# A sandwich layer's last block: its steps and the fed-in items of other blocks set to other ticks

### What does this kernel compute?

```python
x = x + _layernorm(attn(_layernorm(x)))        # 16 heads of width 8, two score matrices, causal
x = x + _layernorm(ffn(_layernorm(x)))         # 8 experts (hidden 341 -> 352), top 2, and a shared one (192)

# attn, per head
attn = softmax(mask(q k1' * SCALE)) - sigmoid(lambda) * softmax(mask(q k2' * SCALE))
attn = attn / maximum(sum(abs(attn), -1), 1e-6)
out = (attn @ v).reshape(T, 128) @ Wo.T

# ffn: all experts are computed, comb is zero for those that are not in a row's top 2
scores = softmax(xt @ gate_w.T); topk_w, topk_i = top_k(scores, 2)
y = sum_e comb[:, e:e+1] * ((silu(xt @ w1[e]) * (xt @ w3[e])) @ w2[e]) + swiglu(x, sw1, sw2, sw3)
```

### Which lines change?

Only numbers of the tick tables change.

- The third block's routing starts 12 ticks after its last values (position 4) where it started after 8, that is at tick 66 where it was 62.
- The second block's output steps come 14 ticks later (`OUT_LATER`).
- `room`: ticks 62 to 68 and 70 take no item, tick 69 takes one, ticks 71 to 77 one each, later ones two. Before, ticks 62 and 63 took one each, ticks 64 to 71 none, later ones two. So the third block's 13 items stand in ticks 61, 69, 71 to 77 (one each), 78 and 79 (two each), where they stood in 61, 62, 63 (one each) and 72 to 76 (two each); the last block's stand in 80 to 86, where they stood in 77 to 83.
- The last block's chain: some steps move by a tick or a position (its second norm's transpose from the sixth tick after the last values to the seventh), and its items start after 8 ticks where it was 7.
- The combination of head 61 goes from POOL to DVE (`POOL_LAST`).

```diff
@@ -96,7 +96,7 @@
     last_values = [H * b + H - 1 + LAG_V for b in range(NJ)]
     HOPS_FIRST = dict(attT=(1, 1), onT=(3, 0), wo=(4, 1), n2T=(8, 1), logits=(10, 0))
     HOPS_NEXT = dict(attT=(1, 1), onT=(2, 1), wo=(3, 1), n2T=(6, 1), logits=(7, 1))
-    HOPS_LAST = dict(attT=(1, 1), onT=(2, 1), wo=(3, 1), n2T=(6, 1), logits=(7, 1))
+    HOPS_LAST = dict(attT=(1, 1), onT=(2, 1), wo=(3, 1), n2T=(7, 1), logits=(8, 1))
 
 
     POSITIONS, ROUTE_STEPS = 5, 9
@@ -104,35 +104,39 @@
                        x1=(6, 4), x1_stats=(7, 1), x1_var=(7, 3), n2=(8, 2), n2T=(9, 2), logits=(10, 4))
     STEPS_NEXT = dict(den=(0, 3), rden=(1, 1), on=(2, 1), onT=(3, 0), att_stats=(3, 4), att_var=(4, 3), att=(5, 0),
                        x1=(5, 1), x1_stats=(5, 1), x1_var=(5, 2), n2=(6, 1), n2T=(7, 0), logits=(8, 1))
-    STEPS_LAST = dict(den=(0, 3), rden=(1, 1), on=(2, 1), onT=(3, 0), att_stats=(3, 4), att_var=(4, 3), att=(5, 0),
-                       x1=(5, 1), x1_stats=(5, 1), x1_var=(5, 2), n2=(6, 1), n2T=(7, 0), logits=(8, 1))
+    STEPS_LAST = dict(den=(0, 3), rden=(1, 0), on=(2, 1), onT=(3, 1), att_stats=(4, 1), att_var=(4, 2), att=(5, 1),
+                      x1=(5, 1), x1_stats=(5, 1), x1_var=(5, 2), n2=(7, 0), n2T=(8, 1), logits=(9, 1))
+    STEPS_THIRD = dict(STEPS_NEXT)
     HOPS = [HOPS_FIRST] * (NJ - 2) + [HOPS_NEXT, HOPS_LAST]
-    STEPS = [STEPS_FIRST] * (NJ - 2) + [STEPS_NEXT, STEPS_LAST]
+    STEPS = [STEPS_FIRST] * (NJ - 2) + [STEPS_THIRD, STEPS_LAST]
 
     ROUTE_FIRST = (12, 0)
-    ROUTE_NEXT = (8, 4)
-    ROUTE_LAST = (8, 4)
-    for steps, (tick, position) in ((STEPS_FIRST, ROUTE_FIRST), (STEPS_NEXT, ROUTE_NEXT), (STEPS_LAST, ROUTE_LAST)):
+    ROUTE_THIRD = (12, 4)
+    ROUTE_LAST = (9, 4)
+    for steps, (tick, position) in ((STEPS_FIRST, ROUTE_FIRST), (STEPS_THIRD, ROUTE_THIRD), (STEPS_LAST, ROUTE_LAST)):
         steps.update({k: divmod(tick * POSITIONS + position + k, POSITIONS) for k in range(ROUTE_STEPS)})
 
-    FFN_START = (10, 10, 7, 7)
-    STD_ATT = (6, 6, 5, 5)
-    STD_X1 = (8, 8, 6, 6)
+    FFN_START = (10, 10, 7, 8)
+    STD_ATT = (6, 6, 5, 4)
+    STD_X1 = (8, 8, 6, 5)
     OSB = (1, 1, 1, 1)
-    GATE_EXP = (11, 11, 8, 8)
+    GATE_EXP = (11, 11, 8, 9)
     STD_OUT = 5
 
     OUT_STEPS = dict(out_stats=(3, 0), out_var=(3, 3), out=(4, 4), sum=(4, 4))
 
     DOWN_LAG = 2
+    OUT_LATER = (0, 14, 0, 0)
 
 
     WARM_UP, KEEP_UP, KEEP_TICK = 12, 2, 2
 
 
-    EARLY, FLUSH_ROOM = 0, 0
-
-    ABS_LAST, POOL_LAST = 2, 2
+
+
+    EARLY, DRAIN, CHAIN = 2, (-1,), 7
+
+    ABS_LAST, POOL_LAST = 2, 3
 
 
     ABS_2, ABS_3 = (1, 1, 1, 1), (1, 1, 1, 1)
@@ -154,7 +158,8 @@
 
     def room(t):
 
-        return 1 if t < HEADS - EARLY else FLUSH_ROOM if HEADS <= t <= last_values[-1] + 1 else 2
+        since = t - last_values[-1]
+        return 1 if t < HEADS - EARLY or since in DRAIN else 0 if since < 1 else 1 if since <= CHAIN else 2
 
     tick = 0
     for b in range(NJ):
@@ -181,7 +186,7 @@
 
     def finished(tick, offset):
 
-        ends = [down_tick[b, len(batches[b]) - 1] for b in range(NJ)]
+        ends = [down_tick[b, len(batches[b]) - 1] + OUT_LATER[b] for b in range(NJ)]
         return ends.index(tick - offset) if tick - offset in ends else None
 
     def span(t):
```

### What did one profiled run look like?

How to read it: one execution, slowest core, us unless ns; L and a number is a source line. 1 busy time by engine, 2 the same in 40 slices (tenths; PEclk the granted TensorE clock), 3 DMA queues, 4 the chain that set the end, 5 groups by cost and what they waited for, 6 DMA issues and landing times.

```text
span 204.4 us, 5450 instructions; the slowest of 8 cores (197.6 to 204.4 us)
## 1 busy us (share of the span) xinstructions
PE 167.8 (82%) x1400; PEld 130.5 (64%) x1400; DVE 159.9 (78%) x447; ACT 133.8 (65%) x444; POOL 102.4 (50%) x199
## 2 busy tenths in 40 slices
PE   6686776398499699899799698998994899999980
PEld 2243343165277478678488486677793699999970
DVE  2478689959877997789889989799996248769762
ACT  4178789858557585999998778997986222232210
POOL 6325003833775466647888878748884003122101
PEclk9998899859658999999999999999999699899998
DMA  4846324999992000000000000000000000000000
GB/s 116 266 120 159 73 76 105 195 262 146 172 223 51 0 5 2 5 0 3 2 2 3 0 13 6 2 3 0 0 3 3 16 0 0 3 2 2 3 13 13
DMA packets 14602, 10.55 MB, mean 52 GB/s; under 512 B 1068, under 2 KB 14444, under 8 KB 14572
## 3 DMA queue, kind: packets, MB, share of 16 engines
q1 hardware_dynamic: 14156, 10.07, 21.5%
q10 hardware_dynamic: 416, 0.14, 0.3%
HBM read 8.76 MB, written 1.44 MB: 50 GB/s over the span
## 4 chain that ended last, share of the span: by engine, by line
PE 48%; DVE 14%; issue 13%; SPq 9%; ACT 7%; DMA 5%; POOL 3%; DVEq 1%; POOLq 0%; ACTq 0%
PE H L1018 12%; PE S L930 6%; PE S L1018 5%; PE OB L1064 5%; PE YB L1086 4%; PE XB L1038 4%; SPq L400 4%; SPq L405 4%; DVE nm L708 4%; PE OB L1086 3%; ACT ex L560 3%; DMA k_stack<-k_parts 3%; PE S L1086 2%; DMA xin<-x 2%; PE S L956 1%
## 5 line engine op out<-in xcount | busy, mean ns | idle before, releaser
L560 ACT ACTIVATE ex<-S,nm 128x128 f32<-128x128 f32 (+3 forms) x128 | 67.1, 539 | 15.5 <-DVE nm L708 14.9
L708 DVE TENSOR_REDUCE nm<-S 128x1 f32<-128x384 f32 (+3 forms) x88 | 54.6, 633 | 8.9 <-PE S L956 8.7
L930 PE MATMUL S<-k_stack,q_stack 72*128 72x256 bf16 (+2 forms) x96 | 29.8, 343 | 15.2 <-ACT ex L560 11.9
L501 POOL TENSOR_TENSOR rz<-Z,minus_one 128x1 f32<-128x1 f32 x48 | 27.3, 569 | 25.6 <-DVE ex L832 15.7
L1018 PE MATMUL H<-n2T,w1s 128*128 128x128 f32 x160 | 26.7, 291 | 3.0 <-DVE gact L853 2.6
L560 ACT ACTIVATION_READ_ACCUMULATOR ex<-S,nm 128x1 f32 x128 | 27.7, 216 | 0.0
L576 ACT ACTIVATE th<-H 128x256 f32<-128x256 f32 x40 | 15.9, 397 | 17.0 <-PE H L1018 14.3
L1038 PE MATMUL XB<-ident,ex 128*128 128x128 f32 x148 | 25.1, 286 | 1.8 <-ACT xT L591 1.0
L832 DVE SCALAR_TENSOR_TENSOR ex<-ex,negc 128x128 f32<-128x128 f32 (+3 forms) x49 | 25.6, 536 | 1.0 <-POOL negc L502 0.4
L591 ACT COPY xT<-XB 128x512 f32<-128x512 f32 (+2 forms) x45 | 23.7, 527 | 3.7 <-PE XB L1038 3.6
L930 PEld LDWEIGHTS S<-k_stack,q_stack 72*128 72x128 bf16 x96 | 8.9, 102 | 26.6 <-issue 26.1
(11 more groups left out here) (151 smaller groups left out, 285.1 us busy)
## 6 DMA issues: line engine op xcount, KB each, us to landing
k_stack<-k_parts SPq DMA_DIRECT2D x18, 96.0 KB
w1s<-w SPq DMA_DIRECT2D x1, 1408.0 KB, 8.9
w3s<-w SPq DMA_DIRECT2D x1, 1408.0 KB, 8.5
w2s<-w_full SPq DMA_DIRECT2D x1, 1024.0 KB, 9.1
q_stack<-q_parts SPq DMA_DIRECT2D x9, 96.0 KB
k_parts<-parts SPq DMA_DIRECT2D x6, 128.0 KB, 2.3
k_stack<-k_parts SPq DMA_DIRECT2D x12, 48.0 KB
q_parts<-parts SPq DMA_DIRECT2D x3, 128.0 KB, 2.3
```

Source lines behind the costliest of these rows:

```text
L501: then_wait(gp.tensor_tensor(rz[:, i:i + 1], Z[:, zb, 1, h:h + 1], minus_one[:, :], ALU.pow))
L560: ins = nc.scalar.activation(ex[:, u % EXR, m, 0:N], S[f % RING][:, c * N:(c + 1) * N], ACT.Exp, bias=nm[:, u % NMR, m:m + 1], scale=1.0, ...
L708: v.tensor_reduce(dst, src, AX.X, ALU.max, negate=True).then_inc(nm_ready, 1)
L930: mm(sbank[:, c * N:(c + 1) * N], stacks[0][:, h, j * P:(j + 1) * P], stacks[1 + m][:, h, 0:N], start=(c == 0), stop=False, skip_group_che ...
```

### How fast was the old version?

| what | value |
|---|---|
| time, median of 2 runs | 207.07 us (206.57 to 207.57) |
| time of the profiled execution | 206.2 us |
| span of its slowest core (core 0) | 204.4 us; the eight cores 197.6 to 204.4 us |
| granted TensorE clock, cores 0 / 6 / 7 | 0.933 / 0.962 / 0.923 |
| PE busy | 167.8 us, 82% of the span |
| PE weight load busy | 130.5 us, 64% |
| DVE busy | 159.9 us, 78% |
| ACT busy | 133.8 us, 65% |
| POOL busy | 102.4 us, 50% |
| chain that ended last | PE 48%, DVE 14%, issue 13%, SPq 9%, ACT 7%, DMA 5%, POOL 3% |

### Faster or slower?

Faster: a run takes 2.0% less time than it did.

The changed kernel takes 201.87 us (median of 11 runs, 201.08 to 203.78) where the kernel before takes 206.31 us (median of 10 runs, 205.31 to 207.57). The ratio is 0.9797, with a 95% interval of 0.9753 to 0.9841: 4.4 us faster, and the 2% line lies inside the interval, so that the change gives more than 2% isn't shown. Some executions, whatever the kernel, run some per cent longer with the cores of a die at a lower granted clock: the ratios and their intervals leave them out, the medians of all runs don't. In the profiled execution, which took 201.54 us, the slowest core (core 5) has a span of 200.0 us.

What follows compares the result with a forecast made beforehand. DVE and waits behind it bound the kernel up to about 163 us, then PE to 196 us. Winning 3.3 us of idle PE and slow clock, less about 1 us idle, net about 2.4 us, gave 204.6 us (202.5 to 206.9).

Steps and rivals of the forecast that it cites:

- The last values come 3 to 4 us earlier: End of attention: without the POOL wait and third block's routing ahead of the last combinations, last values come 3 to 4 us earlier.
- Of 4.3 us of idle PE and slow clock, 3.3 us are won: Around the end of attention: 2.8 us of idle PE and about 1.5 us of slow clock, 3.3 us counted as won.
- The clock's share: PE around the end of attention: about 1.5 us of slow clock; with fewer gaps the values' 3.90 us should shrink.
- One item a tick leaves PE about 1 us idle in the closing chain: Closing chain: one item a tick leaves PE about 1 us idle while the chain waits on DVE and POOL.
- Two items fewer ahead of the last combinations help DVE: DVE ahead of the last combinations: the products of two items leave the way; no separate size given.
- The two items that now lie behind fall into PE's gaps and cost nothing: PE, ticks 69 and 71: items fall into gaps, including 0.82 us for copied head outputs, avoiding a 1.8 us return.
- The sum: Whole kernel: 3.3 us won against about 1 us of idle PE, net about 2.4 us, so 204.6 us.
- The other side: Closing chain: PE idles 3 to 4 us, clock falls, delayed output steps crowd DVE: 208.5 us; slower by over 2%: 0.05.

### Why was the prediction right in direction and wrong in size?

The main cause of the gain of 4.4 us (about 2.4 us were forecast): in the kernel before, the second block's output steps stood ahead of the last head's combination in DVE's order and made DVE wait 1.61 us for POOL's sums. PE waited 2.03 us behind that, and on six of eight cores its granted clock fell for the last values, which took 3.4 to 4.1 us where they take 2.46 us at full clock. With those output steps placed later and nothing else changed, the stretch from the third block's `n2T` copy to the copy of the last head outputs falls from 19.2 to 15.97 us (median over the cores); with the third block's routing moved behind the last combinations too, to 14.94 us. The whole change has 15.03 us.

- **The last values come 3 to 4 us earlier.** Right, a little low: 4.2 us, and 4.6 us against a second trace of the kernel before. The named parts, the wait for POOL, the routing and the lowered clock, are what the runs found.
- **Of 4.3 us of idle PE and slow clock, 3.3 us are won.** This term was mis-sized, 4.2 us were won, and it is the first step that failed. The six microseconds ahead of the copy of the head outputs show nothing left of either: PE busy for 6.00 us at a clock of 1.00, where it was 4.56 us at 0.72. The clock's share was well estimated: 1.5 us forecast, 1.5 to 2.0 us by the run that filled PE's gap with matmuls on zeros and left the wait in place (17.66 us where two traces of the kernel before have 19.2 and 19.6 us). The prediction held 1 us back, and no row stood behind that; the one reason near it was that head 61's combination on DVE costs something. That move wasn't run alone, but the kernel that leaves it on POOL and moves only the steps has 14.94 us where the whole change has 15.03 us, so it and the items together change 0.1 us there. Once the gap was gone, all eight cores made the last values at full clock, in the changed kernel (2.46 us) as in the kernel with the output steps delayed alone (2.46 us).
- **One item a tick leaves PE about 1 us idle in the closing chain.** Such a gap came, but it was mis-sized too: it is 0.41 us, ahead of the second norm's transpose, where the next step waits for DVE. The drain is 0.7 us longer (41.1 to 41.8 us), and not by idle time. On core 5 of both traces PE makes 306 matmuls there where it made 298, which is one item more, and is busy for 35.70 us where it was 34.65 us; it is idle 0.3 us less, as the 0.82 us wait for the copy of the head outputs is filled and the 0.41 us are new.
- **Two items fewer ahead of the last combinations help DVE.** Wrong. With the items and the chain changed alone, DVE waited 1.96 us for POOL where it had waited 1.61 us, PE waited 2.38 us, and the two stretches together were 1.3 us longer than before. The products were not on the path while POOL's sums were: what DVE saved ahead of the wait it spent in the wait. With the steps delayed they aren't on it either, since without any item moved the stretch is 14.94 us.
- **The two items that now lie behind fall into PE's gaps and cost nothing.** Only partly. The item of tick 69 is worth 0.3 us there: without it the last ticks are 0.6 us shorter and the drain 0.9 us longer. The item of tick 71 fills the 0.82 us wait for the copy of the head outputs, but it is itself the 1.05 us of PE work that the drain has more. The kernel with the steps alone, which moves no item, has the shorter sum of both stretches, 55.99 us against 56.83 us.
- **The sum.** Forecast 3.3 - 1.0, which is 2.3 us and was taken as about 2.4 us, from 207.07 us, that is 204.6 us. The traces have 4.2 - 0.7 = 3.5 us, and 3.8 us against the second trace of the kernel before. The start was also 0.8 us too high, as the kernel before has a median of 206.31 us over ten runs. What is left of the distance to 201.87 us, 0.6 to 0.9 us, is not shown to come from the change: in the traced pair 0.7 us of it is a lowered clock in the drain of the kernel before on its slowest core, and 0.3 us lies ahead of both stretches, where the two kernels issue the same work.
- **The other side.** PE idle for 3 to 4 us in the closing chain and DVE crowded by the delayed output steps, 208.5 us, did not come about. The delayed steps cost the drain nothing that can be seen: it is 41.05 us with them as it was without.

### What carries over to other kernels?

On an engine that runs in order, look first for a step that waits on a slow helper engine and stands ahead of work on the path; a step that nobody needs yet can go behind it, here at no cost that the traces show, and two numbers in the tables gave all that the whole set of changes gave. Price such a wait together with what it does to the clock: here 1.6 us of waiting cost 3.2 us. Work that was taken off DVE ahead of its wait for POOL won nothing while that wait stood. So test the parts of a schedule change one by one; here the new ticks of the items and the closing chain were the part that cost time.

### What did the runs show of the hardware?

The same gap on PE doesn't cost every core the same. In the first trace of the kernel before, cores 5 and 6 had the gap and kept a clock of 1.00 through the last values (2.46 us), the other six fell (a mean of 0.60 over 3.90 us on core 0); in its second trace all eight fell. The time is that of the slowest core, so such a gap costs 1.5 to 2.0 us as soon as the core that ends last is among those that fall. On core 0 the clock was 0.50 from 159 to 161 us, 0.61 in the next microsecond and 1.00 from 162 us on, ahead of the copy at 162.63 us, so the 0.60 is a mean of two levels. By the Trainium skill, "TensorE: Matmul & The Clock Gate", Part 1, this gate has two states, 1.2 and 2.4 GHz; the 0.50 and the 1.00 agree with them.

A routing step that compares two columns of 128x1 took 1.24 us before (from 149.93 us on) and 0.15 us after. Before, POOL's combination of a head ran beside it:

```profile
149.87 1.27 POOL L512 TENSOR_TENSOR ex<-scaled,ex 128x512 f32<-128x512 f32 x1
```

The step ends when POOL's instruction does. It took 1.24 to 1.27 us on every core of every traced run that kept the routing in its old place, but for one, and 0.15 us where the routing was moved. The one is core 0 of the kernel with the items and the closing chain alone. There the step came just ahead of POOL's instruction, and DVE's next one, a combination that takes 0.75 us with no such neighbour, took 1.84 us:

```profile
145.98 0.15 DVE L691 TENSOR_TENSOR cgt<-m 128x1 f32<-128x1 f32 x1
146.05 1.84 DVE L837 SCALAR_TENSOR_TENSOR ex<-ex,negc 128x512 f32<-128x512 f32 x1
146.07 1.27 POOL L517 TENSOR_TENSOR ex<-scaled,ex 128x512 f32<-128x512 f32 x1
```

The reverse is there too: in the changed kernel POOL's coefficient for a head took 0.85 us, beside a combination on DVE that ended at 148.90 us, where others take 0.34 us.

```profile
148.16 0.74 DVE L837 SCALAR_TENSOR_TENSOR ex<-ex,negc 128x512 f32<-128x512 f32 x1
148.27 0.85 POOL L507 TENSOR_SCALAR negc<-Z,rz,nlam 128x1 f32<-128x1 f32 x1 [0.18 <-POOL rz L506]
```

The Trainium skill, "SBUF — State Buffer", section "SBUF: two separate sides", says that a DVE instruction with two SBUF inputs and a GpSimd instruction that reads SBUF share a port pair under an exclusive lock, so that the second one waits for the first to end. The traces agree, with 1.24 us for an operation of 0.15 us. A tiny operation was thus as dear as the neighbour that it met. How much of the 1.0 us that the routing's move gave is this collision wasn't isolated.
